# Seven more matmuls of the cleared tile ahead of the first chunk's products, and new orders of work

### Which function is being tuned?

```python
def tower(x, W, b, qk, ov, W_r, W_k, W_v, mu_r, mu_k):        # x: (64, 3, 224, 224) fp32, model width 256
    p = patches(x, 16)                                         # (64, 196, 768)
    h = einsum('npd,ed->npe', p, W) + b + pos
    n = layernorm(h)
    s = einsum('bsd,de,bte->bst', n, qk, n) / 16               # causal mask, then softmax
    h = h + einsum('bst,btd,de->bse', softmax(causal(s)), n, ov)
    n = layernorm(h)
    prev = shift_by_one_token(n)
    xr, xk = mu_r * n + (1 - mu_r) * prev, mu_k * n + (1 - mu_k) * prev
    r = sigmoid(xr @ W_r.T)
    return h + r * (square(relu(xk @ W_k.T)) @ W_v.T)
```

### What was edited?

A function `fill` is added, which does one matmul of the cleared tile into a PSUM bank. Six stand between the warm-up and the first product of chunk 0, one between the first product and the second. In `embed_first`, one product of chunk 2 moves ahead of one of chunk 1. The lists of all engines, the banks and the choice of engine for many steps are written anew, with nothing else added to or taken from the computation. In the start, the high parts of the first four weight chunks go from ScalarE to VectorE, and those of the patches of chunks 2 and 3 from VectorE to ScalarE.

```diff
 BANKS = {
-    "E": {0: (3, 7,), 1: (4, 1,), 2: (3, 6,), 3: (4, 0,)},
+    "E": {0: (3, 0,), 1: (3, 2,), 2: (3, 6,), 3: (1, 5,)},
...
+    "W": {0: (6, 7, 4, 3, 3, 0, 5, 3,)},
 }
...
-    "x2_normal": "aavvaaaavvaaaavv", "first_high": "--vva-vv-", "first_low": "--vvv-vv-", "wp_high": "aaaava",
+    "x2_normal": "aavvaavvvvaavvaa", "first_high": "--aav-va-", "first_low": "--vvv-vv-", "wp_high": "vvvvav",
...
         @block.scalar
...
-            wp_high_part(act, 0); wp_high_part(act, 1); wp_high_part(act, 2); wp_high_part(act, 3); first_high_part(act, 4)
-            embedding(act, 0, 0); wp_high_part(act, 5); embedding(act, 0, 1); hidden_high(act, 0, 0); patches_high(act, 2, 0)
+            first_high_part(act, 2); first_high_part(act, 3); wp_high_part(act, 4); first_high_part(act, 7); embedding(act, 0, 1)
+            patches_high(act, 1, 2); patches_high(act, 2, 0); patches_high(act, 2, 1); embedding(act, 1, 0)
...
         @block.vector
...
-            wp_low_part(dve, 1); columns_ready(); first_high_part(dve, 2); wp_low_part(dve, 2); first_low_part(dve, 2)
-            first_high_part(dve, 3); first_low_part(dve, 3); wp_low_part(dve, 3); wp_high_part(dve, 4); wp_low_part(dve, 4)
+            wp_high_part(dve, 0); columns_ready(); wp_high_part(dve, 1); wp_low_part(dve, 0); wp_high_part(dve, 2)
+            wp_low_part(dve, 2); first_low_part(dve, 2); wp_high_part(dve, 3); first_low_part(dve, 3); wp_low_part(dve, 3)
...
         @block.tensor
...
             def warm(o, count):
                 for _ in range(count):
                     pe.matmul(o[:, 0:128], warm_tile[:], warm_tile[:], start=True, stop=True)
+
+            def fill(k, *free):
+
+                wait(pe, *free)
+                pe.matmul(bank("W", 0, k)[:, 0:128], warm_tile[:], warm_tile[:], start=True, stop=True)
...
             pe.wait_ge(ident_made, 1)
-            embed_first(0, 1); embed_first(0, 0); embed_first(1, 0); embed_first(1, 1); embed_first(2, 0); embed_first(2, 1)
-            embed_first(3, 0); embed_first(3, 1); embed_first(4, 0); embed_first(5, 0); embed_first(4, 1); embed_first(5, 1)
+            fill(4); fill(5); fill(7); fill(1); fill(6); fill(0); embed_first(0, 1); fill(2); embed_first(0, 0); embed_first(1, 1)
+            embed_first(2, 1); embed_first(1, 0); embed_first(2, 0); embed_first(3, 0); embed_first(3, 1); embed_first(4, 0)
+            embed_first(4, 1); embed_first(5, 0); embed_first(5, 1); embed_chunk(6, 1); embed_chunk(6, 0, embed_T.done(0, 0))
```

More of the change, by code:

```diff
@@ L75 @@
 ENGINES = {
-    "x2_normal": "aavvaaaavvaaaavv", "first_high": "--vva-vv-", "first_low": "--vvv-vv-", "wp_high": "aaaava",
[L77 to L82, removed]
+    "x2_normal": "aavvaavvvvaavvaa", "first_high": "--aav-va-", "first_low": "--vvv-vv-", "wp_high": "vvvvav",
+    "wp_low": "vgvvvv", "pat_high": "-vaaaaaaa", "pat_low": "-vvvgvggv", "last_gated": "vv", "embed_T": "vaavavav",
+    "ht_done": "avavvava", "q_done": "vvaaavva", "p_normal": "aaavavvaavvaavaa", "pt_done": "aavvaavvaaaaaaaa",
+    "z_high": "vavaavaa", "prev_r": "aaaaaaaa", "prev_k": "aaaaaaaa", "relu_done": "aaaaavva", "kk_done":
+    "aavaaaaa", "result_done": "vgvgvgv", "ov_high": "v", "ov_low": "g", "added": "vv", "x_line_copied": "avvv",
+    "w_high": "v-ava", "w_low": "v-vgg", "h_high": "vvavvava", "h_low": "vgvgvvvg", "r_high": "aaaavaav", "r_low":
+    "gggvgvgg", "k_high": "aaaaaaaa", "k_low": "gggvgggv", "kk_high": "aaaavava", "kk_low": "gggvvvvv",
 }
@@ L549, in _ @@
                 sp.dma_start(first[:, n, :], head[n]).then_inc(first_came[n], 16)
[L550 to L553, removed]
+            chunk_of_second(6); chunk_of_second(7); patches(1, 1); patches(1, 2); patches(2, 0); patches(2, 1); weight(0)
+            patches(2, 2); patches(3, 0); patches(3, 2); weight(3); weight(4); patches(3, 1); line_of_x(0); row_of_x(0); weight(1)
+            line_of_x(1); row_of_x(1); weight(2); line_of_x(2); row_of_x(2); line_of_x(3); row_of_x(3); store(0, 0); store(0, 1)
+            store(1, 0); store(1, 1); store(2, 0); store(2, 1); store(3, 0); store_last(0); store_last(1)
             for k in range(2):
@@ L591, in _ @@
             pool.wait_ge(power_made, 1)
[L592 to L598, removed]
+            wp_low_part(pool, 1); hidden_low(pool, 0, 1); patches_low(pool, 2, 1); rstd_of_x(0); patches_low(pool, 3, 0)
+            patches_low(pool, 3, 1); rstd_of_x(1); hidden_low(pool, 1, 1); weight_low_part(pool, 3); rstd_of_x(2)
+            ov_low_part(pool); hidden_low(pool, 3, 1); weight_low_part(pool, 4); rstd_of_x(3); rstd_of_y(0); rstd_of_y(1)
+            k_low_part(pool, 0, 0); k_low_part(pool, 0, 1); r_low_part(pool, 0, 0); r_low_part(pool, 0, 1); rstd_of_y(2)
+            k_low_part(pool, 1, 0); kk_low_part(pool, 0, 0); r_low_part(pool, 1, 0); kk_low_part(pool, 0, 1); rstd_of_y(3)
+            k_low_part(pool, 2, 0); k_low_part(pool, 2, 1); kk_low_part(pool, 1, 0); r_low_part(pool, 2, 0); result(pool, 0, 1)
+            k_low_part(pool, 3, 0); r_low_part(pool, 3, 0); r_low_part(pool, 3, 1); result(pool, 1, 1); result(pool, 2, 1)
         @block.scalar
@@ L622, in _ @@
[L622 to L641, removed]
@@ new lines, in _ @@
+            patches_high(act, 1, 2); patches_high(act, 2, 0); patches_high(act, 2, 1); embedding(act, 1, 0)
+            patches_high(act, 2, 2); patches_high(act, 3, 0); line_of_x_copy(act, 0); embedding(act, 2, 0); ht_part(act, 0, 0)
+            patches_high(act, 3, 1); ht_part(act, 1, 0); hidden_high(act, 1, 0); exponential(0, 0); exponential(0, 1)
+            patches_high(act, 3, 2); hidden_high(act, 2, 1); exponential(0, 2); normal(act, 0, 0); q_part(act, 1, 0)
+            exponential(0, 3); q_part(act, 1, 1); embedding(act, 3, 0); halve(act); weight_high_part(act, 2); normal(act, 0, 1)
@@ new lines, in _ @@
+            normal(act, 0, 2); ht_part(act, 2, 1); q_part(act, 2, 0); exponential(1, 0); pt_part(act, 0, 0); exponential(1, 1)
+            pt_part(act, 0, 1); exponential(1, 2); normal(act, 1, 0); exponential(1, 3); hidden_high(act, 3, 1)
+            z_high_part(act, 0, 1); normal(act, 1, 3); weight_high_part(act, 4); pt_part(act, 1, 0); pt_part(act, 1, 1)
+            ht_part(act, 3, 1); exponential(2, 0); exponential(2, 1); q_part(act, 3, 1); normal(act, 2, 0); exponential(2, 2)
+            exponential(2, 3); pt_part(act, 2, 0); normal(act, 2, 3); pt_part(act, 2, 1); pt_part(act, 2, 2)
@@ new lines, in _ @@
+            z_high_part(act, 1, 1); pt_part(act, 2, 3); exponential(3, 0); exponential(3, 1); exponential(3, 2); exponential(3, 3)
+            normal(act, 3, 0); normal(act, 3, 2); x2_tokens(act, 0, 0); x2_tokens(act, 0, 1); normal(act, 3, 3)
+            z_high_part(act, 2, 0); pt_part(act, 3, 0); previous_k(act, 0, 0); previous_k(act, 0, 1); pt_part(act, 3, 1)
+            pt_part(act, 3, 2); pt_part(act, 3, 3); previous_r(act, 0, 0); previous_r(act, 0, 1); k_high_part(act, 0, 0)
+            k_high_part(act, 0, 1); x2_tokens(act, 1, 0); x2_tokens(act, 1, 1); z_high_part(act, 3, 0); z_high_part(act, 3, 1)
@@ new lines, in _ @@
+            r_high_part(act, 0, 0); r_high_part(act, 0, 1); previous_r(act, 1, 0); previous_k(act, 1, 0); relu(act, 0, 0)
+            previous_r(act, 1, 1); relu(act, 0, 1); square(act, 0, 0); previous_k(act, 1, 1); kk_high_part(act, 0, 0)
+            k_high_part(act, 1, 0); k_high_part(act, 1, 1); square(act, 0, 1); x2_tokens(act, 2, 2); x2_tokens(act, 2, 3)
+            kk_high_part(act, 0, 1); r_high_part(act, 1, 0); previous_k(act, 2, 0); previous_r(act, 2, 0); r_high_part(act, 1, 1)
+            relu(act, 1, 0); tanh(0, 0); tanh(0, 1); relu(act, 1, 1); previous_r(act, 2, 1); previous_k(act, 2, 1)
@@ new lines, in _ @@
+            k_high_part(act, 2, 0); x2_tokens(act, 3, 2); k_high_part(act, 2, 1); x2_tokens(act, 3, 3); kk_high_part(act, 1, 0)
+            square(act, 1, 1); tanh(1, 0); kk_high_part(act, 1, 1); r_high_part(act, 2, 1); previous_r(act, 3, 0)
+            previous_k(act, 3, 0); relu(act, 2, 0); previous_k(act, 3, 1); previous_r(act, 3, 1); k_high_part(act, 3, 0)
+            k_high_part(act, 3, 1); tanh(1, 1); square(act, 2, 0); square(act, 2, 1); kk_high_part(act, 2, 1); tanh(2, 0)
+            r_high_part(act, 3, 0); relu(act, 3, 1); tanh(2, 1); square(act, 3, 0); square(act, 3, 1); kk_high_part(act, 3, 1)
@@ L647, in _ @@
+            tanh(3, 0); tanh(3, 1)
         @block.vector
@@ L794, in _ @@
-            statistics_x(0, 0); patches_low(dve, 1, 2); statistics_x(0, 1); hidden_low(dve, 0, 0); chunk_sum(dve, 0)
-            patches_low(dve, 2, 0); patches_high(dve, 2, 1); embedding(dve, 1, 0); statistics_x(0, 2); statistics_x(0, 3)
-            ht_part(dve, 0, 0); variance_gap_x(0); patches_low(dve, 2, 2); variance_square_x(0); chunk_sum(dve, 1); variance_x(0)
-            statistics_x(1, 0); centre(0); patches_high(dve, 3, 1); statistics_x(1, 1); weight_low_part(dve, 0)
```

(124 more changed lines are left out.)

8 lines of the change are left out of this document (removed), and 28 rows, old and new, of the table BANKS.

### What did one profiled run look like?

One profiled execution on the slowest core, in us unless ns is written; L12 is line 12 of the kernel. 1 busy time (PEld: TensorE's weight loads), 2 busy tenths in 40 slices (PEclk: granted clock), 3 DMA queues, 4 the chain that ended last, 5 costly groups with the idle time before them and its releaser, 6 DMA issues.

```text
span 112.8 us, 2145 instructions; the slowest of 8 cores (111.0 to 112.8 us)
## 1 busy us (share of the span) xinstructions
PE 106.0 (94%) x662; PEld 102.0 (90%) x662; DVE 90.3 (80%) x273; ACT 66.3 (59%) x162; POOL 38.5 (34%) x48
## 2 busy tenths in 40 slices
PE   6946999999999999999999999999999999999970
PEld 6815889999999999999999999999999999999970
DVE  0058887779874976969797899999999999999972
ACT  5213062340831592671769738989999998967410
POOL 6300000553065730343002030047689396343000
PEclk9999599999999999999999999999999999999999
DMA  3989988992007030002000200000000000303034
GB/s 94 253 249 297 292 293 194 296 302 102 3 1 147 1 60 0 0 3 47 8 6 3 38 17 0 0 6 0 0 0 0 0 0 12 142 0 142 0 142 142
DMA packets 5578, 9.29 MB, mean 82 GB/s; under 512 B 568, under 2 KB 3904, under 8 KB 5568
## 3 DMA queue, kind: packets, MB, share of 16 engines
q1 hardware_dynamic: 5568, 9.17, 28.5%
HBM read 7.55 MB, written 1.61 MB: 81 GB/s over the span
## 4 chain that ended last, share of the span: by engine, by line
PE 86%; DMA 6%; DVE 3%; SPq 1%; issue 1%; DVEq 0%
PE bank L835 20%; PE bank L836 19%; PE bank L837 19%; PE bank L974 8%; PE bank L954 7%; DMA first<-in_first 6%; PE bank L859 6%; PE bank L995 2%; PE bank L963 2%; PE bank L891 2%; SPq L549 1%; PE bank L877 1%; DVE gate L781 1%; PE bank L956 1%; DVE gate L774 1%
## 5 line engine op out<-in xcount | busy, mean ns | idle before, releaser
L283 POOL TENSOR_TENSOR hL<-hT,hH 128x392 fp32r<-128x392 f32 x5 | 5.7, 1136 | 21.4 <-ACT hH L277 15.5
L974 PE MATMUL bank<-PT,ht 98*128 98x196 f32 (+1 forms) x64 | 9.9, 299 | 0.0
L397 ACT ACTIVATE hT<-bank,first 128x392 f32<-128x392 f32 x5 | 2.9, 588 | 11.8 <-PE bank L837 7.8
L974 PEld LDWEIGHTS bank<-PT,ht 98*128 98x128 f32 x64 | 9.7, 190 | 0.0
L954 PE MATMUL bank<-hT,q 128*98 128x98 f32 (+1 forms) x64 | 9.2, 289 | 0.0
L571 POOL TENSOR_TENSOR rstd_shift<-var_epsY,minus_half 98x4 f32<-98x4 f32 x4 | 4.1, 1030 | 14.6 <-DVE var_epsY L700 14.6
L566 POOL TENSOR_TENSOR rstd<-var_epsX,minus_half 98x4 f32<-98x4 f32 x4 | 4.1, 1013 | 14.7 <-DVE var_epsX L700 14.7
L606 ACT ACTIVATE P<-P,neg_max 98x98 f32<-98x98 f32 (+1 forms) x16 | 6.5, 411 | 4.0 <-DVE neg_max L741 4.0
L835 PE MATMUL bank<-pat1H,WpH 128*128 128x392 f32 x16 | 6.0, 373 | 2.4 <-DVE pat1L L283 2.0
L673 DVE BATCH_NORM_STATS2 statX<-bank 98x6 f32<-98x256 f32 x16 | 6.5, 422 | 2.0 <-PE bank L859 2.0
L283 POOL TENSOR_TENSOR xkL<-xk,xkH 128x392 fp32r<-128x392 f32 x6 | 6.2, 1036 | 4.5 <-DVE xkH L277 2.7
(11 more groups left out here) (174 smaller groups left out, 376.2 us busy)
## 6 DMA issues: line engine op xcount, KB each, us to landing
first<-in_first SPq DMA_DIRECT2D x6, 328.0 KB, 6.5
pix<-in_x SPq DMA_DIRECT2D x5, 392.0 KB, 7.9
out<-gate SPq DMA_DIRECT2D x7, 196.0 KB, 1.9
first<-in_x SPq DMA_DIRECT2D x3, 392.0 KB, 5.8
row_x<-stored_line_x SPq DMA_DIRECT2D x4, 150.1 KB
pix<-in_x SPq DMA_DIRECT2D x2, 196.0 KB, 8.6
qk<-in_attn_qk SPq DMA_DIRECT2D x1, 256.0 KB, 10.2
first<-in_ffn_W_k SPq DMA_DIRECT2D x1, 256.0 KB, 4.9
```

Of the source, the lines that this page charges most:

```text
L283: return eng.tensor_tensor(o, full, f32(high), ALU.subtract)
L974: mm = pe.matmul(bank("Z", a, m)[:, i * T + k * TT:(i + 1) * T], ht[a % HT_RING][:, 2 * i + k, e], PT[a % 2][:, i, key_block(k)], start=k ...
```

### What were the times without the change?

| what | value |
| --- | --- |
| median of 3 runs | 115.73 us (115.34 to 115.78) |
| the profiled execution's own time | 115.01 us |
| its span, slowest core (6) | 112.8 us |
| spans of the eight cores | 111.0 to 112.8 us |
| TensorE matmul busy | 106.0 us (94%) |
| TensorE weight load busy | 102.0 us (90%) |
| VectorE busy | 90.3 us (80%) |
| ScalarE busy | 66.3 us (59%) |
| GpSimd busy | 38.5 us (34%) |
| TensorE's share of the chain that ended last | 86% |
| share in it of the loads of `first` | 6% |

### What did the forecast say?

TensorE, busy 94% of the span, was taken to bound the kernel, except at the start. The sum was 115.73 - 0.3 - 0.7 (fewer clock falls) + 0.3 (reordered start) = about 115.0 us, range 114.1 to 116.1.

### Did it help?

The kernel now needs 1.1% more time.

The changed kernel took 116.73 us (median of 20 runs, 115.89 to 117.69) where the kernel before took 115.65 us (median of 20 runs beside them). The ratio is 1.011 (95% interval 1.0082 to 1.0139): slower by 1.1%; the medians are 1.1 us apart. In some executions, on any kernel, the cores of one die or of both stood at a granted clock of about 0.83 and took some 13 us longer; every ratio leaves such executions out, and every median span leaves such dies out.

A forecast was written before the change was run, and what follows sets the result against it.

The forecast's parts named there:

- the searched orders move little: From 12 us to the end: TensorE all but unbroken in old and new orders, so the new lists change little.
- The added matmuls cost nothing at the end: In the start: fourteen passes of 0.12 us, 1.6 us in all, fit into TensorE's waits before chunks 1 and 2.
- the way to the other side: In the start: passes at warm-up pace, 14 in 3.34 us, first products 1.3 us late, 116.6 us; slower by over 0.5%: 0.18.
- Fewer falls of the clock: Half-speed clock near 11 us on core 6: avoiding it gains 0.3 us in the profiled execution, 0.7 us in timed runs.
- The reordered start: In the start: two fp32 passes of chunk 1 go behind a product of chunk 2, adding 0.3 us.

### Why was the prediction wrong?

It said 115.0 us, and 116.73 us was measured, on the other side of 115.65 us.

The main cause: the new orders gave the splitting of the last weight (`w4L`, 128x512) to GpSimd in the middle of the kernel, and for its 1.29 us a tiny VectorE operation stood still, 1.26 us in place of 0.16. What VectorE does next, the low part of pair 0's attention result, was late, and TensorE lost 0.90 us ahead of the output projection (1.08 us from one product to the next in place of 0.18). TensorE is all but unbroken behind it, so this reached the end on every core. With that one operation given back to VectorE, the median span of a core fell from 113.00 to 112.20 us, where the kernel before has 111.75 us beside it: 0.8 of the 1.25 us.

Point by point:

- *"From 12 us on TensorE is all but unbroken in both orders, so the searched orders move little."* This is the step that failed. It was read from the kernel before and carried over to lists that had not been followed. An unbroken TensorE is what makes the orders matter: any new wait is paid in full. From first transpose to last matmul TensorE took 92.5 us before and 93.7 after. The diff showed `"w_low"` going from `v-vvv` to `v-vgg`; which neighbour that GpSimd operation would meet was the question to ask, and the trace of before had the price of a bad one: a negation of the same kind that met a GpSimd subtraction took 0.80 us there (51.62 us, core 0) in place of 0.16.
- *The added matmuls cost nothing at the end.* Right in its outcome, but their length was mis-sized. They were put at 0.12 us a pass; they took 0.11 us on core 0 and up to 0.20 us on the others. So the way to the other side, that they run at the pace of the warm-up (0.22 us a pass) and cost 0.9 us, was half true: the pace came near it, the cost did not come. The wait ahead of chunk 2 had room for the longer passes too, which the prediction had not worked out; that part is luck. Added alone to the kernel before they left the first transpose where it was (15.4 us on average against 15.5) and gave a ratio of 0.9992 (0.9962 to 1.0021), and the changed kernel without them was still 1.4% above before (0.9% to 2.0%).
- *Fewer falls of the clock give 0.3 + 0.7 us.* Wrongly sized: the added matmuls alone changed the time of the kernel before by -0.4% to +0.2%, so at most some 0.4 of this 1.0 us could have come from them. The 0.7 us between the profiled execution and the median of before was put down to falls. Of the executions of the kernel before whose cores were recorded later, only 5 of 19 on one chip and 6 of 16 on another had a core at 0.986 or less, so the median execution has no such core. Nor did the matmuls stop the falls: in the changed kernel 5 of 19 executions had cores at 0.978 to 0.985, with spans of 114.8 to 115.2 us against a median core of 113.45 us.
- *The reordered start costs 0.3 us.* The first transpose came on average 0.3 us later, in a scatter of over 1 us. The other traces point the same way: averaged over the cores, it starts at 15.5 to 15.9 us in the six with the new orders, at 15.4 and 15.5 us in the two with the old ones (two cores left out, one at half speed and one that waited 1.7 us for a chunk). No experiment took the start apart, so this is supported and not shown.

The rest, some 0.45 us of the median core, was not run down. About 0.3 us of it lies behind the first transpose, where the profile books no wait (92.8 us with the operation given back, 92.5 before); the start may be the remainder.

That the two engines exclude each other here is seen in three placements of the same subtraction. At 56.7 us on GpSimd the negation beside it took 1.26 us; moved to 66.7 us, a negation of the next pair took 2.18 us, the first wait vanished, and a wait of 1.41 us arose elsewhere; on VectorE the first negation took 0.17 us. The Trainium skill, "SBUF — State Buffer", section "Who interferes with whom", says that VectorE and GpSimd share a pair of ports, that one holds it for a whole instruction, and that a `tensor_scalar`, the form of this negation, can be among the operations that need it. The trace agrees: the negation ended 0.03 us behind GpSimd's operation. That it is this pair of ports that held it was not tested apart.
